# Low halves of the first layer weights: subtracted by VectorE instead of GpSimd during attention

### What does this kernel compute?

```python
sim = jnp.einsum('bhid,bhjd->bhij', q, k)
attn = jax.nn.softmax(sim, axis=-1)
out = jnp.einsum('bhij,bhjd->bhid', attn, v)
```

### What does the change do?

The subtraction that makes a low half leaves GpSimd's loop and goes into VectorE's. In passes 1 to 3 VectorE makes the piece of the block before, behind the addition of the second of the four steps; the last piece of a pass follows the loop by itself. GpSimd only adds.

```diff
--- before.py
+++ after.py
@@ -820,18 +820,8 @@
                             g.tensor_tensor(sums[:, mine], sums[:, mine], probs[j][:, mine], ALU.add)\
                                 .then_inc(pool_summed, 1)
 
-                    with pool.Fori(0, KB - PIECES if p else KB) as b:
+                    with pool.Fori(0, KB) as b:
                         pool_sums(b)
-                    if p:
-                        pool.wait_ge(w_staged, 16 * STAGES * p)
-                        with pool.Fori(KB - PIECES, KB) as b:
-                            pool_sums(b)
-                            n = b - (KB - PIECES)
-                            pool.wait_ge(w_hi, PIECES * (p - 1) + n + 1)
-                            pool.sem_inc(passed, 1)
-                            at = bass.ds(4 * XWO + PIECES * (p - 1) + n, 1)
-                            g.tensor_tensor(lo_pieces[:, at, :], staged_pieces[:, bass.ds(n, 1), :],
-                                            hi_pieces[:, at, :], ALU.subtract).then_inc(w_lo, 1)
 
             @block.vector
             def _(dve):
@@ -875,7 +865,8 @@
                     mine = slice(CUT[p], 2 * TOK)
                     v.memset(sums[:, mine], 0.0).then_inc(dve_cleared, 1)
                     dve.wait_ge(dve_cleared, p + 1)
-                    with dve.Fori(0, KB) as b:
+
+                    def block_work(b, piece):
                         for j in range(SUB):
                             if p + 1 < PAIRS:
                                 tile_max(p + 1, b, j)
@@ -884,6 +875,23 @@
                             dve.wait_ge(dve_summed, P_BUFS + step)
                             v.tensor_tensor(sums[:, mine], sums[:, mine], probs[j][:, mine], ALU.add)\
                                 .then_inc(dve_summed, 1)
+                            if piece and j == 1:
+                                n = b - (KB - PIECES)
+                                dve.wait_ge(w_hi, PIECES * (p - 1) + n)
+                                at = bass.ds(4 * XWO + PIECES * (p - 1) + n - 1, 1)
+                                v.tensor_tensor(lo_pieces[:, at, :], staged_pieces[:, bass.ds(n - 1, 1), :],
+                                                hi_pieces[:, at, :], ALU.subtract).then_inc(w_lo, 1)
+
+                    with dve.Fori(0, KB - PIECES + 1 if p else KB) as b:
+                        block_work(b, False)
+                    if p:
+                        dve.wait_ge(w_staged, 16 * STAGES * p)
+                        with dve.Fori(KB - PIECES + 1, KB) as b:
+                            block_work(b, True)
+                        dve.wait_ge(w_hi, PIECES * p)
+                        at = slice(4 * XWO + PIECES * p - 1, 4 * XWO + PIECES * p)
+                        v.tensor_tensor(lo_pieces[:, at, :], staged_pieces[:, PIECES - 1:PIECES, :],
+                                        hi_pieces[:, at, :], ALU.subtract).then_inc(w_lo, 1)
                     if p + 1 < PAIRS:
                         pair_max(p + 1)
                     if p >= 2:
```

### What did one profiled run look like?

How to read it: one execution, slowest core, us unless ns; L and a number is a source line. 1 busy time by engine, 2 the same in 40 slices (tenths; PEclk the granted TensorE clock), 3 DMA queues, 4 the chain that set the end, 5 groups by cost and what they waited for, 6 DMA issues and landing times. The chain is left out here.

```text
span 2422.3 us, 40078 instructions
## 1 busy us (share of the span) xinstructions
PE 2229.9 (92%) x13127; PEld 1130.6 (47%) x13239; DVE 1752.1 (72%) x2616; ACT 1135.7 (47%) x1722; POOL 1022.4 (42%) x687
## 2 busy tenths in 40 slices
PE   6899999988989989989799999999999999999858
PEld 3344444432323223223247575656657575756433
DVE  7788888867979979987565666757565666667573
ACT  4223323223444434445456564646556565646353
POOL 0333333337979979979722222203031222222040
PEclk9999999998999989999899999999999999999978
DMA  3233333324322232233133324232324333242230
GB/s 122 76 109 108 120 116 108 118 92 140 91 78 85 84 107 89 82 118 91 45 113 123 114 88 125 91 108 96 122 83 136 96 122 114 88 124 92 89 104 22
DMA packets 156205, 244.06 MB, mean 101 GB/s; under 512 B 12096, under 2 KB 64448, under 8 KB 156096
## 3 DMA queue, kind: packets, MB, share of 16 engines
q1 hardware_dynamic: 156096, 242.44, 30.9%
HBM read 205.71 MB, written 36.70 MB: 100 GB/s over the span
## 5 line engine op out<-in xcount | busy, mean ns | idle before, releaser
L820 POOL TENSOR_TENSOR h_lo<-h_lo,probs 128x896 f32<-128x896 f32 (+1 forms) x272 | 533.8, 1962 | 37.4 <-ACT probs L923 17.9
L1212 POOL TENSOR_TENSOR l_rstd<-l_var_eps,neg_half 128x1 f32<-128x1 f32 x68 | 65.7, 966 | 846.7 <-DVE l_var_eps L1264 846.7
L59 PE MATMUL l_mm<-l_xt_hi,wt_hi 128*128 128x256 f16 (+3 forms) x1568 | 420.3, 279 | 2.6 <-DVE l_xt_lo L1253 1.5
L61 PE MATMUL l_mm<-l_xt_hi,wt_lo 128*128 128x256 f16 (+3 forms) x1568 | 419.5, 278 | 0.4
L60 PE MATMUL l_mm<-l_xt_lo,wt_hi 128*128 128x256 bf16 (+3 forms) x1560 | 417.2, 278 | 0.0
L923 ACT ACTIVATE probs<-sc 128x1024 f32<-128x1024 f32 x272 | 275.5, 1024 | 296.5 <-PE sc L971 168.7
L885 DVE TENSOR_TENSOR h_lo<-h_lo,probs 128x128 f32<-128x128 f32 (+1 forms) x272 | 309.0, 1136 | 45.3 <-ACT probs L923 44.5
L845 DVE TENSOR_REDUCE pmax<-mx 128x1024 f32 x204 | 249.0, 1221 | 36.4 <-PE mx L958 28.6
L982 PE MATMUL pv<-probs,vb 128*64 128x512 f32 x1088 | 266.0, 610 | 0.0
L61 PE MATMUL l_tok<-wt_hi,h_lo 128*128 128x512 f16 x576 | 218.3, 379 | 1.7
L970 PE MATMUL sc<-q_hi,ka 128*128 128x512 f16 x544 | 211.9, 390 | 8.3 <-ACT q_lo L906 5.2
(11 more groups left out here) (271 smaller groups left out, 3934.7 us busy)
## 6 DMA issues: line engine op xcount, KB each, us to landing
stage<-in_L_attn_Wf SPq DMA_DIRECT2D x64, 1024.0 KB, 5.3
keys<-wt_hi SPq DMA_DIRECT2D x34, 512.0 KB, 3.9
ka<-keys SPq DMA_DIRECT2D x136, 128.0 KB, 2.7
vb<-values SPq DMA_DIRECT2D x68, 256.0 KB, 2.8
stage<-in_ctx SPq DMA_DIRECT2D x16, 1024.0 KB, 5.2
values<-wt_lo SPq DMA_DIRECT2D x16, 1024.0 KB, 6.2
stage<-in_L_ffn_f SPq DMA_DIRECT2D x16, 1024.0 KB, 5.3
kh<-keys SPq DMA_DIRECT2D x68, 128.0 KB, 2.7
```

The costliest lines, as they stand in the source:

```text
L59: pe.matmul(out, lh, rh, start=first, stop=False, **kw)
L61: return pe.matmul(out, ll, rh, start=False, stop=last, **kw)
L820: g.tensor_tensor(sums[:, mine], sums[:, mine], probs[j][:, mine], ALU.add)\
```

### What were the times without the change?

| what | value |
|---|---|
| time, median of 3 runs | 2423.6 us (2421.53 to 2429.54) |
| time of the profiled execution | 2424.05 us |
| its span | 2422.3 us |
| TensorE busy (share of the span) | 2229.9 us (92%) |
| VectorE busy | 1752.1 us (72%) |
| ScalarE busy | 1135.7 us (47%) |
| GpSimd busy | 1022.4 us (42%) |

### What was expected?

Piece blocks were taken as bound by VectorE and GpSimd taking turns, at 10.1 us each: 22 blocks x 0.6 us = 13 us more, plus about 1 us for lone subtractions, gave 2437 us, range 2412 to 2456.

### What happened to the run time?

Run time stayed within half a per cent, down by 0.32%.

The changed kernel takes 2416.49 us (median of 8 runs, 2413.38 to 2419.24), the kernel before 2423.38 us (median of 8, 2420.86 to 2429.54). The ratio is 0.9968 with a 95% interval of 0.9957 to 0.998: about 7 us, or 0.3%, faster. The profiled execution of the changed kernel has a span of 2415.0 us, that of the kernel before 2422.3 us.

The account below looks back on a forecast made before the run.

Parts of the forecast that it names:

- What the subtraction cost on GpSimd: Piece blocks of passes 1 and 2: 9.5 us against 8.7 plain, 0.8 us a block, some 20 us over 24 blocks.
- VectorE's additions wait for GpSimd's, in turns: Attention steps: a 128-column addition needs about 170 ns; the other 0.9 us is waiting until GpSimd's current addition ends.
- The subtraction needs a fifth turn: Piece blocks: behind VectorE's addition, with GpSimd's next pending, five turns make 10.8 us; 10.1 us taken, 0.6 us more each.
- The way to the other side: Subtraction slips in directly behind VectorE's addition, no turn lost: blocks 9.0 to 9.4 us, kernel 2416 us; faster by over 0.3%: 0.27.
- Pass 3, the last one, changes nothing: Pass 3 of attention: TensorE stays full, so nothing was expected there.

### Why was the prediction wrong?

The prediction was slower, 2437 us with a range of 2412 to 2456; the kernel is faster, at 2416.5 us for 2423.4 us. The time lies in the range, the direction is wrong. In what follows a piece block is a block of passes 1 to 3 in which a low half is subtracted, a plain block one without; a turn is one addition of GpSimd, 2.17 us, during which an addition or a subtraction of VectorE has to wait.

- **What the subtraction cost on GpSimd: right in kind, a little small.** The prediction had a piece block of 9.5 us from TensorE's busy share (18.26 of 20 us; the row it names has 18.27), 0.8 us above a plain one and about 20 us in all. The GpSimd lengths that it set beside this add up to 9.6 us, with a subtraction of 1291 ns that is a mean over three passes: it takes 1.21 us in passes 1 and 2 and mostly 1.61 us in pass 3. The timelines make it 9.69 us a block against 8.72 us for a plain one, 0.97 us; with that subtraction cut to 8 of 512 columns in pass 1 alone, blocks there fell to 8.73 us and the pass from 165.5 to 155.0 us.
- **VectorE's additions wait for GpSimd's, in turns: right.** An addition of 128 columns takes 0.28 us when GpSimd is idle, somewhat above the 0.17 us that was scaled from a wider one, and 0.9 to 1.1 us when GpSimd adds too.
- **The subtraction needs a fifth turn: this is the step that failed.** The prediction had GpSimd's next addition already pending when VectorE's short addition ends. In the trace GpSimd's next addition is there before VectorE's ends at 802.67 us, but so is the subtraction: both are recorded at 802.60 us, in 20 blocks of 20 GpSimd's 0.00 to 0.04 us after, and VectorE goes first: 0.68 us, without a wait, and GpSimd's next addition comes 2.70 us later instead of 2.16. The block is 9.18 us, not 10.1, so piece blocks became 0.51 us shorter and not 0.6 us longer. That the order decides was shown by putting the subtraction one place ahead, in front of the addition: then the addition is in most blocks the one that comes late and takes 2.17 us, and the kernel takes 2453.8 us. Blocks with a late addition took 10.1 to 10.8 us there at a granted clock of 1.00, up to the 10.8 us of five turns, so the size of a lost turn was read well; that one would be lost was not. (That those blocks average 10.9 us is chance: blocks of 8.7 us without a lost turn stand beside blocks of 12.3 to 14.0 us at a granted clock of 0.75 to 0.87.)
- **The way to the other side: what happened.** The prediction named blocks of 9.0 to 9.4 us and 2416 us in case the subtraction slips in directly behind the addition; measured are 9.18 us and 2416.5 us. That the total fits so closely is partly luck: in two pairs of profiles pass 3 with its end, which it put at nothing, was 2.0 and 0.3 us shorter, and a single change of pass moved by up to 3.6 us between two executions of one kernel.
- **Pass 3, the last one, changes nothing: wrong in its parts, small in the net.** The pass is 3.4 to 5.1 us shorter over two pairs of profiles, because GpSimd no longer ends about 5 us behind VectorE, and the end is 3.1 us longer, because the scaling of the pair before no longer hides there. With pass 3 alone put back to GpSimd the kernel took 2416.4 us, the same as changed.

The main cause of the measured outcome: in these instructions GpSimd and VectorE exclude each other (VectorE's addition takes 0.28 us with GpSimd idle and up to 2.17 us behind one of its additions), and together they fill the piece blocks of passes 1 and 2, so what counts is how long a low half occupies the two. On GpSimd it made the block 0.97 us longer than a plain one, on VectorE, behind the short addition, 0.46 us (cut to 8 columns in pass 1 it cost nothing, 8.72 us). Eleven blocks a pass at 0.51 us are 5.6 us; about 0.6 us goes back to the lone subtraction at the end of the pass, ahead of the scaling of the next maxima, and passes 1 and 2 are 3.1 to 4.9 us shorter each over two pairs of profiles. (The 3.1 us are of a pass 1 that began at a granted clock of 1.00 before and 0.87 after; where both began at 0.83 to 0.84 it was 4.9 us.) The rule of issue order in the Trainium skill, "SBUF — State Buffer", section "Who interferes with whom", would have put the question as which instruction begins first; the traces agree: behind the addition the subtraction begins 0.00 to 0.04 us ahead of GpSimd's addition and goes first, and in the other order GpSimd's addition begins at 805.55 us, ahead of VectorE's at 805.91 us, and goes first.

What stays open: the segments where the change acts are 7.7 and 11.5 us shorter in two pairs of profiles, while the medians differ by 6.9 us (4.8 to 10.4 us by the interval). The difference lies within what the clock at the changes of passes and the start of the attention move from one execution to the next, but no run separates it further. And why VectorE's subtraction comes those 0.00 to 0.04 us ahead isn't shown: in the program GpSimd's addition waits for the end of the one before it, VectorE's subtraction for no such thing, but no run takes that wait away.

### What carries over to other kernels?

When two engines take turns at something, don't count a turn for each instruction: ask which engine's next instruction begins first. A short instruction followed at once by another of the same engine can pass as one turn, and the same two in the other order can cost two; here that one place was worth 37 us, a lower clock in some blocks included. And an engine that ends late may be hiding another's work: when it becomes faster, look at what stood under its tail.

### What did the runs show of the hardware that was not expected?

Two VectorE instructions in a row went through without GpSimd between them when the second began ahead of GpSimd's next addition, by as little as 0.00 to 0.04 us, and not when it began after it. Behind an addition of 128 columns the subtraction always began first and took 0.68 us; behind one of 512 columns it took 1.75 us where GpSimd's addition began 0.39 us before it and 0.68 us where it began 0.3 us before GpSimd's, both in one execution of the same kernel; an addition of 128 columns behind a subtraction took 2.17 us or 0.28 us by the same rule. The kernel before lost a turn, too, once a block: VectorE's addition took 2.15 us where GpSimd's subtraction of 1.21 us ended just before VectorE's maximum of 1.21 us did. And after the same wait of TensorE at a change of passes (2.04 us before, 2.64 us changed) its granted clock stood at 0.50 or at 1.00, which made that change 8.6 to 9.6 us or 6.0 us long, not always at the same one for the same kernel.
